# Twelve chunks in the first routing group, and the two best experts by max and max_index

## The edit

The first group takes 12 chunks; two chunks are read in each of iterations 0 to 5, then one in each of 6 to 8 (before: two in 0 to 3, one in 4 to 10). `xT` has 8 buffers instead of 6. The prefix sums and counts go to `p_xt`, the bank of the transposes, instead of `p_lg`, and the transposes of the last chunk wait for the first positions. The two best experts come from `max` and `max_index` for each tile of 16 logits, instead of ten operations for each batch. The routing steps stand in other iterations, and the copies and transposes of the last chunk of an iteration stand later in it.

```diff
-FIRST = 10
+FIRST = 12
-XB = 6
+XB = 8
-FULL_TILES = 20
-OWN_LINES = 14
-FREE_CHUNKS = 3
+FULL_TILES = 28
+OWN_LINES = 12
+FREE_CHUNKS = 4
-    BATCHES = [(0, 12), (12, 20), (20, 28), (28, 36), (36, 40), (40, 56), (56, 64)]
-    HALVES = [[(0, 20), (20, 40)], [(0, 24)]]
+    BATCHES = [(0, 12), (12, 20), (20, 28), (28, 36), (36, 44), (44, 48), (48, 64)]
+    HALVES = [[(0, 24), (24, 48)], [(0, 16)]]
-        READ = {i: [2 * i + 1, 2 * i + 2] for i in range(4)} | {i: [i + 5] for i in range(4, NCH - 5)}
+        READ = {i: [2 * i + 1, 2 * i + 2] for i in range(6)} | {i: [i + 7] for i in range(6, NCH - 7)}
 # ScalarE's loop
-                for c in read(i):
+                for c in read(i)[:-1]:
                     copy_xT(c)
                 rec_in(i, 1)
+                for c in read(i)[-1:]:
+                    copy_xT(c)
-                if i == 5:
+                if i == 6:
                     exponentials(0)
-                if i == 11:
+                if i == 12:
                     exponentials(1)
 # VectorE
-            def first_of(q, source, best, which):
...
-            def route_second(q):
...
             def route_top(q):
                 a, b = BATCHES[q]
+                t0 = TILES[0].start if a in TILES[0] else TILES[1].start
                 dve.wait_ge(s_lgc, b // TT)
+                for t in range(a, b):
+                    last = nc.vector.max(best8[:, t - t0], lg[:, t])
+                last.then_inc(s_best, 1)
+                dve.wait_ge(s_best, q + 1)
+                for t in range(a, b):
+                    last = nc.vector.max_index(index8[:, t - t0], best8[:, t - t0], lg[:, t])
+                last.then_inc(s_index, 1)
+                dve.wait_ge(s_index, q + 1)
 # route_keys takes the indices from index8 (one operation fewer), shift_logits the values from best8
 # key_bases, positions, prefix: p_xt[:, 0:] in place of p_lg[:, at:]
 # VectorE's loop
-                if 1 <= i <= 5:
+                if 1 <= i <= 6:
                     route_top(i - 1)
-                    route_second(i - 1)
-                if i == 5:
+                if i == 6:
                     shift_logits(0)
-                if i == 6:
-                    route_keys(0)
+                if i == 7:
                     count_keys(0)
-                if i == 7:
+                if i == 8:
                     key_bases(0)
                     positions(0, 0)
-                if i == 8:
+                if i == 9:
                     positions(0, 1)
-                if i == 9:
+                if i == 10:
                     tile_keys(0)
-                    route_top(5)
-                if i == 10:
-                    route_second(5)
                 if i == 11:
                     route_top(6)
-                    route_second(6)
+                if i == 12:
                     shift_logits(1)
-                if i == 12:
                     route_keys(1)
+                if i == 13:
                     count_keys(1)
-                if i == 13:
+                if i == 14:
                     key_bases(1)
+                if i == 15:
                     positions(1, 0)
-                if i == 14:
-                    tile_keys(1)
                 for c in STATS.get(i, []):
                     ln_stats(c)
                 rec_scan(i, 0)
+                if i == 6:
+                    route_keys(0)
                 rec_scan(i, 1)
                 if read(i):
                     copy_logits(read(i))
-                if i == 6:
+                if i == 7:
                     probabilities(0)
                 shared_gated(i)
-                if i == 12:
+                if i == 14:
                     probabilities(1)
+                if i == 15:
+                    tile_keys(1)
 # TensorE
             def transpose_x(c):
+                if c == NCH - 1:
+                    pe.wait_ge(s_pos, 1)
             def logits(chunks):
-                if first in (12, 13):
-                    pe.wait_ge(s_pos, first - 11)
             def prefix(g, k):
-                pe.wait_ge(s_lgc, NCH if g else 12 + k)
+                pe.wait_ge(s_xTe, NCH if g or k else NCH - 1)
             def slot_transpose(n):
                     pe.wait_ge(s_xTe, NCH)
+                    pe.wait_ge(s_pos, len(HALVES[0]) + 1)
 # TensorE's loop
-                for c in read(i)[:1]:
+                for c in read(i)[:-1]:
                     transpose_x(c)
                 up(i, 2)
                 up(i, 3)
-                for c in read(i)[1:]:
-                    transpose_x(c)
                 if i >= 1:
                     rec_down(i - 1)
                     shared_down(i - 1)
+                for c in read(i)[-1:]:
+                    transpose_x(c)
                 up(i, 4)
                 up(i, 5)
                 if read(i):
                     logits(read(i))
-                if i == 6:
+                if i == 7:
                     prefix(0, 0)
-                if i == 7:
+                if i == 8:
                     prefix(0, 1)
-                if i == 12:
+                if i == 13:
                     prefix(1, 0)
```

More of the change, by code:

```diff
@@ L105, in recurrent_moe_block @@
         ones = sb("ones", [P, P], BF16)
-        rev = sb("rev", [P, E])
         iota4 = sb("iota4", [P, BLOCK], U32)
@@ L155, in recurrent_moe_block @@
         prod = sb("prod", [P, 2, CT])
-        TB = max(b - a for a, b in BATCHES)
         TG = max(len(t) for t in TILES)
         lg = sb("lg", [P, NT, E])
[L160 to L163, removed]
         k_a, k_b, k_c, k_d, k_e = (sb(f"k_{n}", [P, TG], U32) for n in "abcde")
@@ L183, in recurrent_moe_block @@
         ptmp = sb("ptmp", [P, LINES, 24])
-        eq = moved.rearrange("p l t -> p (l t)")[:, 0:TB * E].rearrange("p (t e) -> p t e", e=E)
-        lg2 = ptmp.rearrange("p l t -> p (l t)")[:, 0:TB * E].rearrange("p (t e) -> p t e", e=E)
+        best8 = moved.rearrange("p l t -> p (l t)")[:, 0:TG * 8].rearrange("p (t k) -> p t k", k=8)
+        index8 = ptmp.rearrange("p l t -> p (l t)")[:, 0:TG * 8].rearrange("p (t k) -> p t k", k=8).bitcast(U32)
         pos = sb("pos", [P, NT], U32)
@@ L207, in recurrent_moe_block @@
                                     sem("shared_copied"))
-        s_step = sem("routing_step")
+        s_step, s_best, s_index = sem("routing_step"), sem("best_found"), sem("best_indexed")
         s_shf, s_exp, s_w4 = sem("shifted_ready"), sem("exp_done"), sem("block_weights_ready")
@@ L222, in recurrent_moe_block @@
         block = ctx.enter_context(nc.Block())
-        CONSTS = 17
+        CONSTS = 16
         OFF_HG, OFF_S = E, E + 4 * P
@@ L305, in _ @@
             nc.gpsimd.memset(ones[:, :], 1.0).then_inc(s_const, 1)
-            nc.gpsimd.iota(rev[:, :], [[-1, E]], base=E, channel_multiplier=0,
-                           allow_small_or_imprecise_dtypes=True).then_inc(s_const, 1)
             nc.gpsimd.iota(iota4[:, :], [[1, BLOCK]], base=0, channel_multiplier=0).then_inc(s_const, 1)
@@ L550, in shared_gated, with route_top @@
                   .then_inc(s_gated, 1)
-            def per_expert(a, n):
-                return a.rearrange("p (t e) -> p t e", e=1).to_broadcast([P, n, E])
-            def first_of(q, source, best, which):
-                nonlocal steps
+            def route_top(q):
                 a, b = BATCHES[q]
[L559 to L576, removed]
-                dve.wait_ge(s_lgc, b // TT)
[L578 to L584, removed]
@@ L586, in route_second @@
-            def route_second(q):
-                a, b = BATCHES[q]
-                first_of(q, lg2[:, 0:b - a], m1, 1)
+                t0 = TILES[0].start if a in TILES[0] else TILES[1].start
+                dve.wait_ge(s_lgc, b // TT)
+                for t in range(a, b):
[4 more added lines that the diff above has]
+                    last = nc.vector.max_index(index8[:, t - t0], best8[:, t - t0], lg[:, t])
@@ L595, in route_keys @@
                 slope, product = (tables[:, k:k + 1].bitcast(U32).to_broadcast([P, n]) for k in range(2))
-                i0, i1 = i01[:, 0, a:b], i01[:, 1, a:b]
+                i0, i1 = index8[:, 0:n, 0], index8[:, 0:n, 1]
+                i01 = index8[:, 0:n, 0:2].rearrange("p t k -> p k t")
                 d, e, m4, c2, both = k_a[:, 0:n], k_b[:, 0:n], k_c[:, 0:n], k_d[:, 0:n], k_e[:, 0:n]
-                nc.vector.tensor_scalar(i01[:, :, a:b], r01[:, :, a:b], -1.0, float(E), ALU.mult, ALU.add).then_inc(s_step, 1)
-                dve.wait_ge(s_step, steps + 1)
                 nc.vector.tensor_tensor(d, i0, i1, ALU.bitwise_xor).then_inc(s_step, 1)
                 nc.vector.tensor_scalar(c2, i0, 1, 6, ALU.logical_shift_right, ALU.bitwise_and).then_inc(s_step, 1)
-                dve.wait_ge(s_step, steps + 3)
+                dve.wait_ge(s_step, steps + 2)
                 nc.vector.tensor_scalar(e, d, 1, None, ALU.logical_shift_left).then_inc(s_step, 1)
```

(35 more changed lines are left out.)

## What the kernel has to compute

```python
xn = _layernorm(x)
hidden, gate = jnp.split(xn @ W_hg, 2, axis=-1)
log_z, log_coeffs = jax.nn.log_sigmoid(gate), -jax.nn.softplus(gate)
log_values = jnp.log(jax.nn.relu(hidden) + 0.5) + log_z
s = heinsen_associative_scan_log(log_coeffs, log_values) @ W_out
shared = (silu(xn @ Sg) * (xn @ Su)) @ Sd
topk_p, topk_i = jax.lax.top_k(softmax(xn @ Wr), 2)      # 16 experts
cw = zeros.at[token, topk_i].add(topk_p)
routed = sum over e of silu(xn @ Wg[e]) * (xn @ Wu[e]) @ Wd[e] * cw[:, e]
return x + s * silu(routed + shared)
```

## Baseline

| | before |
|---|---|
| median of three runs | 386.0 us |
| profiled execution, its time | 381.29 us |
| profiled execution, its span | 379.5 us |
| TensorE (PE) busy | 311.8 us, 82% |
| VectorE (DVE) busy | 252.9 us, 67% |
| ScalarE (ACT) busy | 242.6 us, 64% |
| GpSimd (POOL) busy | 207.2 us, 55% |
| mean granted TensorE clock | 0.938 |

### Profiler output for the unedited kernel

How to read it: one execution, slowest core, us unless ns; L and a number is a source line. 1 busy time by engine, 2 the same in 40 slices (tenths; PEclk the granted TensorE clock), 3 DMA queues, 4 the chain that set the end, 5 groups by cost and what they waited for, 6 DMA issues and landing times.

```text
span 379.5 us, 6022 instructions
## 1 busy us (share of the span) xinstructions
PE 311.8 (82%) x1532; PEld 201.4 (53%) x1532; DVE 252.9 (67%) x637; ACT 242.6 (64%) x518; POOL 207.2 (55%) x243
## 2 busy tenths in 40 slices
PE   0889999997783998396944899999999999999820
PEld 0447666665451765163534465665665665665520
DVE  7489898999941766299640167667667667667730
ACT  2798887899434674495632476776776766776510
POOL 4975543511674777303774306556556556556661
PEclk9999999999896799699996599999999999999985
DMA  8999996900248434590333312545545554440000
GB/s 244 262 444 430 410 434 246 399 3 1 86 155 306 168 130 151 180 343 27 138 145 120 108 63 79 162 125 165 163 135 156 163 155 129 146 109 24 21 0 1
DMA packets 27984, 63.82 MB, mean 168 GB/s; under 512 B 3701, under 2 KB 22784, under 8 KB 27056
## 3 DMA queue, kind: packets, MB, share of 16 engines
q1 hardware_dynamic: 20880, 45.78, 35.8%
q0 software_dynamic: 6784, 17.06, 12.2%
q10 hardware_dynamic: 288, 0.60, 0.5%
HBM read 29.52 MB, written 35.21 MB: 171 GB/s over the span
## 4 chain that ended last, share of the span: by engine, by line
PE 54%; DVE 13%; another core or an unknown queue 9%; issue 9%; ACT 8%; POOL 3%; DMA 1%; POOLq 0%; DVEq 0%; ACTq 0%
PE p_u L976 20%; PE p_s L1001 12%; PE p_u L903 8%; PE p_sh L988 5%; PE p_s L914 4%; PE p_xt L952 3%; DVE rec L535 2%; ACT xn L392 2%; PE p_sh L923 2%; POOL out L341 2%; DVE prod L549 1%; PE p_lg L884 1%; DVE rec L541 1%; DMA arena<-in_x 1%
## 5 line engine op out<-in xcount | busy, mean ns | idle before, releaser
L341 POOL DMA_INDIRECT out<-arena x84 | 90.5, 1077 | 68.5 <-DVE arena L804 35.0
L903 PE MATMUL p_u<-xT,w_front 128*128 128x512 f32 x192 | 97.4, 636 | 12.5 <-ACT silu_s L422 7.4
L335 POOL DMA_INDIRECT slots<-arena,pos x64 | 69.0, 1078 | 38.1 <-issue 17.6
L976 PE MATMUL p_u<-arena 128*128 x168 | 81.4, 608 | 0.0
L780 DVE TENSOR_TENSOR rec<-p_u,rec 128x512 f32<-128x512 f32 x42 | 29.1, 692 | 53.6 <-ACT rec L458 49.2
L1001 PEld LDWEIGHTS p_s<-arena,rec 128*128 128x128 f32 x336 | 41.0, 191 | 35.3 <-issue 35.3
L903 PEld LDWEIGHTS p_u<-xT,w_front 128*128 128x128 f32 x192 | 34.8, 200 | 43.4 <-issue 42.0
L1001 PE MATMUL p_s<-arena,rec 128*128 x336 | 48.1, 286 | 3.2 <-DVE arena L795 1.4
L914 PEld LDWEIGHTS p_s<-w_tail,rec 128*128 128x128 f32 x256 | 34.2, 209 | 13.3 <-issue 13.3
L976 PEld LDWEIGHTS p_u<-arena 128*128 128x128 f32 x168 | 29.6, 197 | 20.9 <-issue 20.9
L541 DVE TENSOR_TENSOR_SCAN rec<-rec 128x512 f32<-128x512 f32 x32 | 39.3, 1228 | 1.1
(11 more groups left out here) (130 smaller groups left out, 449.7 us busy)
## 6 DMA issues: line engine op xcount, KB each, us to landing
slots<-arena SPq DMA_DIRECT2D x4, 4116.0 KB, 27.3
arena<-slots SPq DMA_DIRECT2D x42, 392.0 KB
arena<-in_W_lines SPq DMA_DIRECT2D x2, 2688.0 KB, 11.9
arena<-in_x SPq DMA_DIRECT2D x16, 256.0 KB, 5.3
arena<-in_W_lines SPq DMA_DIRECT2D x1, 2304.0 KB, 9.5
out<-arena POOLq DMA_INDIRECT x84
slots<-arena,pos POOLq DMA_INDIRECT x64
w_front<-in_W_front ACTq DMA_DIRECT2D x1, 392.0 KB, 3.6
```

The costliest lines, as they stand in the source:

```text
L335: pool.indirect_dma_start(slots, index, xrow[:, t], None).then_inc(s_disp[t % WINDOW], 16)
L341: pool.indirect_dma_start(out, index, xg[:, n % RX, h, X], None, bounds_check=T - 1, oob_is_err=False)\
L903: nc.tensor.matmul(p_u[:, n % 4], w_front[:, UPS[q]:UPS[q] + P], xT[:, c % XB], start=True, stop=True)\
L976: last = nc.tensor.matmul(p_u[:, n % 2 * 2 + h], xsT[:, n % 2, h * P:(h + 1) * P], w_lines[:, bass.DynSlice(line_at[2 * n + h], 4 * P)], s ...
```

## Measured

Run time went down by 5.0%.

The changed kernel takes 363.28 us, the median of ten runs from 362.20 to 365.56 us, against 385.05 us (380.62 to 388.98) of the kernel before: a ratio of 0.9503, 95% interval 0.9454 to 0.9552.

The account below looks back on a forecast made before the run. VectorE and TensorE were taken to bound the loop's first 208 us in turns, with ScalarE's dispatch gaps mostly staying. Gains of 2 us and 5 us less 3 us back made 4 us: 381 us predicted, range 372 to 391.

Parts of the forecast that it names:

- 4 us of gain from the schedule: Whole kernel: 2 us for cheaper selection and 5 us for better spread, less 3 us back for positions.
- The step that failed: Dispatch of rows: begins an iteration later with the same rows, most gaps stay; one fewer would give another 7 us.
- four gaps with an unknown releaser, 35.5 us in all: Inside the dispatch of rows: ScalarE gaps of 12.07, 9.36, 7.14 and 6.97 us, named the larger cost.
- The better spread: Sixteen loop iterations, first 208 us: routing on VectorE holds TensorE back less, 5 us gained.
- The cost of the positions in the last iteration: Last loop iteration: the second group's positions stand ahead of its scans, about 3 us on the path.
- The cheaper selection: Two best experts on VectorE: 128 small instructions, 20.1 us, replace seventy steps, about 21.7 us; dependent gaps go; 2 us gained.
- The rival named for the other side: Last transposes wait on first positions, with one more later-dispatch gap: 395 us; slower outcome given chance 0.18.
- The gap it was to add: Later dispatch of rows: one more gap of 9 us, part of the case ending at 395 us.

## Looking back

### Why the prediction was wrong

It said 381 us, within 372 to 391; the kernel takes 363.28 us, against 385.05 us before. It counted 4 us of gain from the schedule and nothing from the gaps in ScalarE's work; 4 us off its 386.0 us would have been 382 and not 381.

**The step that failed** is "the dispatch begins an iteration later and moves the same rows, so I expect most gaps to stay". It read four gaps with an unknown releaser, 35.5 us in all, as a fixed price of the dispatch, and all as ScalarE's, though the chain's waits of 12.07 and 9.36 us end at VectorE. The number of rows is the same, but the loss is not fixed: ScalarE's waits of this kind fall from 35.1 us to 5.3 us in the loop and 5.5 us after it. This is the main cause of the shorter loop, and so of the measured outcome; the better schedule, below, is the other. With the dispatch left out of both kernels no such gap occurs, and the lead of the changed loop, from its first to its last product (one `prod` of VectorE in each iteration), falls from 24.9 to 9.7 us; the dispatch cost the loop 24.1 us before and costs it 8.9 us now. These 15.2 us, put at nothing, are the largest term that the forecast lacked. They come from one execution of each kernel. By the median times of the whole kernels the lead falls from 21.8 to 11.6 us when the dispatch is left out (two runs of each without it), so about half of the gain hangs on the dispatch and half on the schedule.

What the gaps are could be read before the change. The matmuls that the waiting engines need are recorded up to 10.9 us ahead of the wait's end, so it is TensorE's increments that come late. ScalarE's and VectorE's recorded updates come within 0.013 us of the end of their instructions in the same trace. The Trainium skill's page "Perfetto Trace Analysis", section "Summary: the profiler window per engine type", says that a TensorE record ends at an estimate and leaves out the propagation of its semaphore. By that rule an increment may come after the recorded end, and the trace agrees: the copy of the logits starts 10.9 us after the end of their matmuls.

**Where the loss went.** A later start matters by itself: with the first dispatch of the kernel before held from 96.76 to 111.43 us, iteration 8 took 9.98 instead of 22.54 us, iteration 10 16.83 instead of 9.16 us, and the kernel 373.42 us. In the changed kernel the first dispatch starts at 105.00 us, and iteration 8 takes 12.13 us (109.14 - 97.01), as long as without the dispatch (12.17 us); its longest iteration is the 11th, 14.06 us against 8.11 us without the dispatch. Later is not better without end: held until the last read, the dispatch gave a loop 20.1 us shorter and no gain, 386.42 us, as the gaps and late rows moved to the slot stage. The slot stage is longer the more tiles are dispatched in it: 170.5 us with 3 tiles before, 173.7 us with 12 in the changed kernel, 181.9 us with 15 and the later start, 182.7 us with 17 when the dispatch was held until the last read. The larger first group leaves 16 tiles for the second instead of 24; that this is what keeps the count at 12 is argued, not shown alone.

**The better spread** of routing and reads over the iterations, put at 5 us gained and 3 us lost, was right in kind and too small. Without the dispatch, and so without the gaps, the two loops differ by 9.7 us, the new selection included. TensorE's busy share from 80 to 100 us shows part of it: 19.59 of 20 us instead of 15.78. The cost of the positions in the last iteration, 3 us, was too high: without dispatch the last iteration takes 8.64 us in the changed kernel and 7.83 us before it, 0.8 us and not 3.

**The cheaper selection**, put at 2 us, gave nothing. Its busy time was forecast well, 20.1 us for 20.0 us, and that of the ten operations 21.7 us for 21.6 us. But it runs as 192 instructions and not 128, and the gaps between dependent instructions, which were to go, grew from 2.0 to 5.0 us in all: VectorE spends 25.0 us on it instead of 23.6 us. With the ten operations back the changed kernel takes 363.01 us. There too the slot stage starts when slot rows arrive, and a loop that ended 4.7 us earlier only waited longer for them.

**The sum** of the two profiled executions: 0.5 us before the first product, 24.9 us in the loop, minus 3.3 us more wait between the stages (slot rows land later, after 48 tiles instead of 40), minus 3.2 us in the slot stage, gives the 19.0 us between the spans 379.5 and 360.5 us.

**The rival named for the other side**, transposes of the last chunk waiting for the first positions, exists and is small: TensorE waits 2.55 us there. The gap it was to add did not come.

**Open.** Why TensorE's increments come late under this dispatch, and why the stretches of late increments differ in length from one kernel and run to the next, was not settled. The early reads alone gave 361 to 382 us, the selection alone 367 to 384 us, the changed kernel 362 to 366 us; that its slot stage waits for the dispatch rather than for the loop fits its narrow spread, but was not tested. A dispatch with fewer transfers in flight was not tried. Every execution timed here was also recorded, so no run tells whether an unrecorded one has the same gaps. The recording loses updates while the dispatch runs: of TensorE's 96 increments for `p_u` in the loop, 8 are missing in the trace of the kernel before and none with the dispatch left out. In the slot stage updates are missing without any such gap, so whether the recording has a part in the gaps stays open.

### What to carry to other kernels

A wait with an unknown releaser is not a fixed price: look up what the waiting engine needs, and whether its producer is recorded as done long before. If so, find out what else runs in exactly those stretches, leave it out once, and see whether the gaps go. And when a background transfer slows the work beside it, its start and its share in each stage are as much a tuning choice as the work itself: here one wait on it was worth 11 us, and a longer one nothing.

### What was not expected of the hardware

TensorE's increments came up to 10.9 us after the recorded ends of their matmuls while GpSimd dispatched rows by indirect transfers to DRAM, one tile every 1.3 us or so; the recorded increments of ScalarE and VectorE came within 0.013 us. With those transfers left out, in two kernels, no wait ended by an unknown releaser, although the same weights were loaded in bulk. The 84 indirect stores of the slot stage do not do this in the part of the stage after the dispatch: in the kernel before no wait there, from 213 us on, ends by an unknown releaser.
